# A six-layer transformer tower on one core: rows of turned maxima sent by DMA, maxima and turning a step forward, resampler shift in 64 rows

## The chip, the cores and the metric

The kernel runs on 1 core of one Trainium2 chip. The metric is device time in microseconds of one execution. Seven short attentions, six long ones and one resampler in it are touched by the change; they are one program with everything else.

## The reference, cut to what matters

B = 4, S = 256 latents of width D = 128, SC = 1601 context tokens, H = 16 heads. In order:

```
x = x + L0_xcond(ctx, LN(x), cond)     # "resampler": head width 64, keys = 1601 context + 256 latents
x = x + L0_ffn(LN(x))                  # self attention with head width 8, then a mixture of experts
x = x + L1_xcond(LN(x), cond, ctx)     # 6 layers: self attention (256 keys),
                                       # cross attention (1601 keys), feed forward; head width 8
x = x + L1_ffn(x)                      # mixture of experts
attention: scores = q @ k.T * scale;  w = softmax(scores);  out = w @ v
```

The softmax subtracts the largest score of each query. That is what the changed code is about: the kernel finds each query's maximum first, and then computes the scores a second time with the negative maximum added inside the matmul.

## The kernel before, in words

Each stage is one block in which the engines run hand-written orders and wait for each other's semaphores; an all-engine barrier (`clear`) closes a stage.

**The layers' attention** (`attention`, lines 1021 to 1274) runs 13 times: 7 times "short" (256 keys, KT = 2 key tiles) and 6 times "long" (1601 keys, KT = 13). A unit is one batch and four heads; there are 16 units, and a step is one key tile of a unit, so the short form has 32 steps and the long one 208. For each unit:

- SyncE loads K and Q parts into a ring (`kst`, `qst`, lines 1105 to 1111), five DMAs each, the last of them zeros for partitions 0 and 64 of `qst`. The ring holds 8 units in the short form and 3 in the long one.
- `max_pair`: TensorE computes scores with queries on the partitions (lines 1126, 1133), two banks each time out of a ring of three (banks 4 to 6, which the turned output shares). VectorE reduces them to maxima (1235, 1248) and, in the long form, to one negative maximum (1241). TensorE may write a pair only when the reads two banks back are done (1121).
- `turn_max` (1142): TensorE turns the negative maxima into rows 0 and 64 of a bank; ScalarE copies them with two one-partition copies straight into `qst` (1204). The bank is one of two slots that also hold the scores (`order`, `wait_slot`), so a step that follows a row in the order can't start before the step ahead of it has been exponentiated.
- `score` (1156), `Exp` of 128x1024 on ScalarE (1220), `product` with V (1169), `copy_o` of the accumulator on ScalarE (1211), `turn_o` (1179) and `normalise` on VectorE (1260, 1262).

The order is set by constants: `EARLY` is how many steps ahead of the unit before's start the maxima are taken, `TURN_AT` the step (of the unit before) at which they are turned, `pv_at` the step of each product, `COPY_AT` and `TURN_O_AT` those of the output. At one step TensorE issues score, maxima, turned maxima, turned output, products. ScalarE issues the exponential, then the row copies, then the accumulator copy.

**The resampler** (`resampler`, lines 354 to 885) has 32 units of two heads with 8 steps each. A step begins with `shift` (624): two matmuls with one row each (partitions 0 and 64) that write the negative maxima into the score banks; then the scores of bf16 copies for the maxima (608), the fp32 scores (633, written on top of the shift), helper tasks, and the products (647). The denominators are summed by GpSimd (873, 878) and VectorE (804, 809), 512 columns wide, and at the end of a unit four matmuls with ones (587) fold both halves and add over the partitions. An fp32 matmul shows as several instructions in the profile.

Of the kernel before, what the change touches and what calls it, by code (L numbers as in the profile page):

```python
# [8 lines left out]
BF16 = mybir.dt.bfloat16  # L9
U8 = mybir.dt.uint8  # L10
U32 = mybir.dt.uint32
ALU = mybir.AluOpType
# [78 lines left out]
def build_program(nc, T, out):  # L91
# [108 lines left out]
    summed1 = sem("summed1")  # L200

# [152 lines left out]
    def resampler():  # L354
# [11 lines left out]
        SUMS = NSTEP - 1  # L366
# [12 lines left out]
        ones_b = sb(st, "ones_b", [EA + 1, P], BF16)  # L379
# [6 lines left out]
        with ExitStack() as s2:  # L386
# [4 lines left out]
            with nc.Block() as block:  # L391
# [19 lines left out]
                def _(pool):  # L411
                    pool.memset(mbs[:, 1, :], 0.0).then_inc(bias_rows_made, 1)
# [5 lines left out]
                def _(dve):  # L418
                    dve.memset(ones_f[:, :], 1.0)
                    dve.memset(ones_b[:, :], 1.0)  # L420
# [42 lines left out]
        srow = sb(st, "srow", [EA + 1, 2, S], BF16)  # L463
# [71 lines left out]
        with nc.Block() as block:  # L535
# [15 lines left out]
            def _(pe):  # L551
                def aux(n):
# [29 lines left out]
                    elif kind == "sum":  # L582
                        pe.wait_ge(summed, SUMS * (x + 1))
                        pe.wait_ge(summed1, SUMS * (x + 1))
                        for t in range(2):
                            for hh in range(2):
                                mm = pe.matmul(psum[EA * hh:EA * (hh + 1), bank, 0:S], ones_f[:, :], psumm[:, x % 2, hh, t, :],
                                               start=(t == 0), stop=(t == 1))
# [23 lines left out]
                def shift(u, s):  # L612
# [10 lines left out]
                    for hh in range(2):  # L623
                        pe.matmul(psum[0:n, slot + hh, 0:len(own) * S].rearrange("p (t n) -> p t n", n=S), ones_b[EA * hh:EA * hh + 1, 0:n],
                                  srow[EA * hh:EA * hh + 1, u % 2, :].unsqueeze(1).to_broadcast([1, len(own), S]), start=True, stop=False)
# [52 lines left out]
            def _(act):  # L678
                def aux(n):
# [18 lines left out]
                    elif kind == "rows":  # L698
                        act.activation(srow[:, x % 2, :], psum[0:EA + 1, bank, 0:S], ACT.Copy).then_inc(aux_read, 1)
# [42 lines left out]
            def _(dve):  # L742
# [53 lines left out]
                def add_probs(u, s):  # L796
# [9 lines left out]
                    else:  # L806
                        dve.wait_ge(summed1, SUMS * u + s - 1)
                        to = psumm[0:n, u % 2, 1, 0:len(own), :]
                        dve.tensor_tensor(to, to, probs[0:n, g % NP, 1, 0:len(own), :], ALU.add).then_inc(summed1, 1)

# [36 lines left out]
            def _(pool):  # L847
# [13 lines left out]

                root(0)
                mask_row(0)
                for u in range(UNITS):
                    b, p = divmod(u, PAIRS)
                    for s in range(1, NSTEP):
# [8 lines left out]
                        else:  # L875
                            pool.wait_ge(summed, SUMS * u + s - 1)
                            to = psumm[0:n, u % 2, 0, 0:len(own), :]
                            pool.tensor_tensor(to, to, probs[0:n, g % NP, 0, 0:len(own), :], ALU.add).then_inc(summed, 1)  # L878
                    if b + 1 < B:
# [141 lines left out]
    def attention(bufs, NK, k_dram, v, o_tok):  # L1021


        kst, qst, probs, mp, nm, oT, rec, zeros = bufs
# [8 lines left out]
        if long:  # L1033
# [730 lines left out]
```

## Time and profile before

| what | us |
|---|---|
| median of 3 runs (lowest, highest) | 4891.28 (4879.95, 4900.07) |
| the profiled execution's own time | 4859.74 |
| its span, first to last instruction | 4857.9 |
| TensorE busy / VectorE / ScalarE / GpSimd in the span | 3796.8 / 3040.3 / 2598.5 / 707.0 |
| mean granted TensorE clock | 0.897 |

The resampler takes the first fifth of the span, the first short attention and an expert stage follow, then six layers of some 550 us each, then the last experts. Busy shares are means over stages with different limits, so the stages are read one at a time below: by windows first, then by the timeline of one unit. In a timeline row the columns are start, duration, engine, line, operation, out<-in, shapes and count; in brackets stands the idle time ahead of it and what ended it. A matmul's end is modelled, so the distance between starts is the better measure on TensorE.

### The profile page before, as it was taken

To read this page: it belongs to the slowest core of one execution; us is meant where nothing else is said; L and a number is where in the kernel's file an instruction comes from. 1 tells how busy PE (TensorE), PEld (TensorE's weight loads), DVE (VectorE), ACT (ScalarE), POOL (GpSimd) and SP (SyncE) were. 2 spreads that over 40 slices of the span, in tenths; PEclk is the share of its full clock that TensorE was granted. 3 is DMA by queue.
4 is the path that set the end of the run, shared out by engine and by line. 5 is a ranking of instruction groups with operands and counts; after the bars stand their busy time and mean duration, and the time that the engine had idled before them with its cause. 6 is when DMAs were issued, how large, how long until landed. Compare 5 with 4: busy or idle time off the path is not lost. (4 is left out here: it accounts for less than half of the span.)

```text
span 4857.9 us, 85460 instructions
## 1 busy us (share of the span) xinstructions
PE 3796.8 (78%) x32892; PEld 1748.5 (36%) x32892; DVE 3040.3 (63%) x6228; ACT 2598.5 (53%) x3527; POOL 707.0 (15%) x702
## 2 busy tenths in 40 slices
PE   5999999966865886768866787668867688658879
PEld 3555555533623223322333223322233223332236
DVE  4555555554256993579745995569935796559931
ACT  3555555525253773547743675537735576427733
POOL 2333232230013001210013000130013000130000
PEclk9999999977977997879977898779979899779979
DMA  1000000012124221232124120142123221242201
GB/s 51 4 10 4 10 4 1 1 40 74 32 62 115 50 43 52 66 89 45 29 72 115 36 48 24 57 122 49 37 63 85 64 45 32 62 115 43 50 20 31
DMA packets 238809, 236.96 MB, mean 49 GB/s; under 512 B 23438, under 2 KB 209482, under 8 KB 237258
## 3 DMA queue, kind: packets, MB, share of 16 engines
q1 hardware_dynamic: 238410, 231.48, 18.7%
q8 instruction: 269, 4.41, 0.4%
q14 instruction: 130, 1.06, 0.1%
HBM read 137.55 MB, written 93.43 MB: 48 GB/s over the span
## 5 line engine op out<-in xcount | busy, mean ns | idle before, releaser
L1220 ACT ACTIVATE probs<-psum 128x1024 f32<-128x1024 f32 x1472 | 1468.6, 1024 | 535.5 <-PE psum L1156 525.0
L1235 DVE TENSOR_REDUCE mp<-psum 128x1 f32<-128x400 f32 (+1 forms) x3072 | 1602.4, 569 | 179.9 <-PE psum L1126 152.5
L1126 PE MATMUL psum<-kst,qst 57*128 57x400 bf16 (+1 forms) x3072 | 546.8, 351 | 374.5 <-DVE mp L1235 298.3
L1169 PE MATMUL psum<-probs,v_ctx 128*9 128x256 f32 (+1 forms) x9984 | 759.6, 383 | 1.5 <-ACT probs L1220 1.5
L1156 PE MATMUL psum<-qst,kst 57*128 57x256 bf16 (+1 forms) x5888 | 599.3, 283 | 58.2 <-ACT probs L1220 46.5
L771 DVE TENSOR_REDUCE mp<-psum 128x2 f32<-128x928 f32 (+1 forms) x256 | 287.5, 1123 | 290.8 <-PE psum L608 290.7
L310 POOL TENSOR_SCALAR rstd<-mv 128x2 f32<-128x2 f32 x84 | 18.8, 224 | 2914.2 <-DVE mv L336 2913.7
L728 ACT ACTIVATE probs<-psum 128x1024 f32<-128x1024 f32 (+1 forms) x256 | 248.3, 970 | 350.0 <-PE psum L633 348.6
L1156 PEld LDWEIGHTS psum<-qst,kst 57*128 57x128 bf16 (+1 forms) x5888 | 181.4, 97 | 660.8 <-issue 414.9
L1204 ACT ACTIVATE qst<-psum 1x512 bf16<-1x512 f32 x416 | 241.3, 580 | 294.8 <-PE psum L1142 289.8
L1248 DVE TENSOR_REDUCE nm<-psum 128x2 bf16<-128x512 f32 x448 | 290.1, 693 | 163.1 <-PE psum L1133 160.8
L1126 PEld LDWEIGHTS psum<-kst,qst 57*128 57x128 bf16 x3072 | 152.9, 94 | 599.6 <-DVE mp L1235 463.0
L878 POOL TENSOR_TENSOR psumm<-psumm,probs 128x512 f32<-128x512 f32 x192 | 242.6, 1264 | 456.1 <-ACT probs L728 455.8
L647 PE MATMUL psum<-probs,vals 128*64 128x256 f32 (+1 forms) x1920 | 263.5, 393 | 0.0
L633 PE MATMUL psum<-qf,kf 64*128 64x256 f32 (+1 forms) x1920 | 254.6, 381 | 0.0
L1169 PEld LDWEIGHTS psum<-probs,v_ctx 128*9 128x9 f32 (+1 forms) x9984 | 158.4, 89 | 259.7 <-issue 151.8
L993 ACT ACTIVATE hi_layers<-tot_layers 128x400 bf16<-128x400 f32 (+2 forms) x132 | 74.3, 563 | 220.5 <-DMA k_ctx_parts<-lo_layers 119.4
L633 PEld LDWEIGHTS psum<-qf,kf 64*128 64x128 f32 (+1 forms) x1920 | 180.1, 185 | 17.7 <-issue 1.6
L935 DVE TENSOR_TENSOR rest_layers<-tot_layers,hi_layers 128x400 f32<-128x400 f32 (+2 forms) x132 | 106.2, 804 | 126.4 <-ACT hi_layers L993 125.8
L1179 PE MATMUL psum<-ident,oT 128*128 128x128 f32 x416 | 92.2, 305 | 117.5 <-ACT oT L1211 97.8
L1491 ACT ACTIVATE l_moe_h<-psum,l_moe_b 128x512 f32<-128x512 f32 x128 | 87.9, 687 | 172.9 <-PE psum L1433 172.9
L969 POOL TENSOR_TENSOR tot_layers<-mixA_layers,mixB_layers 128x400 f32<-128x400 f32 (+2 forms) x132 | 155.8, 1180 | 132.8 <-DVE mixB_layers L948 132.4
(195 smaller groups left out, 4667.1 us busy)
## 6 DMA issues: line engine op xcount, KB each, us to landing
kst<-k_ctx_parts SPq DMA_DIRECT2D x192, 350.2 KB
qst<-q_parts SPq DMA_DIRECT2D x416, 56.0 KB
k_ctx_parts<-hi_layers SPq DMA_DIRECT2D x72, 300.0 KB, 4.0
k_ctx_parts<-mid_layers SPq DMA_DIRECT2D x72, 200.0 KB, 3.5
kst<-k_self_parts SPq DMA_DIRECT2D x192, 56.0 KB
q_parts<-hi_layers SPq DMA_DIRECT2D x24, 384.0 KB, 2.6
l_moe_w<-in_L_w SPq DMA_DIRECT2D x32, 256.0 KB, 2.7
W<-in_layers SPq DMA_DIRECT2D x7, 1155.0 KB
```

The costliest lines, as they stand in the source:

```text
L633: mm = pe.matmul(psum[0:n, slot + hh, (t % 2) * S:(t % 2 + 1) * S], kf[rows, u % KR, k:k + n], qf[rows, u % QR, :], start=False, stop=(t = ...
L647: mm = pe.matmul(psum[EA * hh:EA * (hh + 1), AB, 0:S], vals[0:n, u // 2 % 2, t, at:at + EA], probs[0:n, g % NP, hh, t % 2, :], start=(t == ...
L728: act.activation(probs[0:n, g % NP, :, 0:len(own), :], psum[0:n, slot:slot + 2, 0:len(own) * S].rearrange("p h (t n) -> p h t n", n=S), AC ...
L771: dve.tensor_reduce(mp[:, w % 2, qt, :, c], psum[:, 4:6, 0:cut[c + 1] - cut[c]], op=ALU.max, axis=AX.X).then_inc(max_read, 1)
L878: pool.tensor_tensor(to, to, probs[0:n, g % NP, 0, 0:len(own), :], ALU.add).then_inc(summed, 1)
L1126: mm = pe.matmul(psum[:, bank(n + hh), 0:cut[c + 1] - cut[c]], qst[rows, r, j, qt * P:(qt + 1) * P], kst[rows, r, j, cut[c]:cut[c + 1]], s ...
L1156: mm = pe.matmul(psum[0:n, slot(("step", s)) + hh, j * S:(j + 1) * S], kst[rows, u % RING, j, k:k + n], qst[rows, u % RING, j, :], start=T ...
L1169: mm = pe.matmul(psum[VW * c:VW * c + VC, AB, 0:S], v[0:n, b, t, 4 * quad + c, :], probs[0:n, m % NP, (2 * hh + j) * S:(2 * hh + j + 1) * ...
L1204: act.activation(qst[64 * hh:64 * hh + 1, r, :, :].rearrange("p j n -> p (j n)"), psum[64 * hh:64 * hh + 1, slot(("row", u)), :], ACT.Copy ...
L1220: act.activation(probs[0:n, s % NP, :], psum[0:n, slot(("step", s)):slot(("step", s)) + 2, :].rearrange("p a n -> p (a n)"), ACT.Exp, scal ...
L1235: dve.tensor_reduce(mp[:, u % 2, 2 * j + qt, hh, c:c + 1], psum[:, bank(n + hh), 0:cut[c + 1] - cut[c]], op=ALU.max, axis=AX.X).then_inc(m ...
L1248: dve.tensor_reduce(nm[:, u % 2, 2 * j:2 * j + 2, 64 * hh:64 * hh + 1].rearrange("p q h -> p (q h)"), psum[:, bank(n + hh), :].rearrange(" ...
```

## The change

In the layers' attention, ScalarE no longer writes the two rows into `qst`. It makes one 65-partition copy of the bank into a new buffer `srow`, and SyncE sends rows 0 and 64 to `qst` by a DMA; the score of a unit's first tile waits for that DMA. SyncE first issues the loads of the whole ring, then alternates rows and loads. In the short form EARLY goes from 2 to 4, TURN_AT from 0 to -1, TURN_O_AT from 5 to 6, and the maxima of units 0 and 1 are turned ahead of the first step; in the long form EARLY goes from 4 to 5, TURN_AT from 10 to 9, TURN_O_AT from KT + 4 to KT + 3, and the doubled product of step 3 moves to step 6. ScalarE copies the accumulator ahead of the rows. In the resampler the shift's matmuls contract over 64 rows, of which one is not zero; GpSimd and VectorE add the two halves of the sums, and two of the four matmuls with ones go.

```diff
-        SUMS = NSTEP - 1
+        SUMS = NSTEP
...
-        ones_b = sb(st, "ones_b", [EA + 1, P], BF16)
+        ones_b = sb(st, "ones_b", [P, P], BF16)
...
+                    pool.memset(ones_b[:, :], 0.0).then_inc(rows_cleared, 1)
...
-                    dve.memset(ones_b[:, :], 1.0)
+                    dve.wait_ge(rows_cleared, 1)
+                    for hh in range(2):
+                        dve.memset(ones_b[EA * hh:EA * hh + 1, :], 1.0)
...
-                        for t in range(2):
-                            for hh in range(2):
-                                mm = pe.matmul(psum[EA * hh:EA * (hh + 1), bank, 0:S], ones_f[:, :], psumm[:, x % 2, hh, t, :],
-                                               start=(t == 0), stop=(t == 1))
+                        for hh in range(2):
+                            mm = pe.matmul(psum[EA * hh:EA * (hh + 1), bank, 0:S], ones_f[:, :], psumm[:, x % 2, hh, 0, :],
+                                           start=True, stop=True)
...
-                        pe.matmul(psum[0:n, slot + hh, 0:len(own) * S].rearrange("p (t n) -> p t n", n=S), ones_b[EA * hh:EA * hh + 1, 0:n],
-                                  srow[EA * hh:EA * hh + 1, u % 2, :].unsqueeze(1).to_broadcast([1, len(own), S]), start=True, stop=False)
+                        rows = slice(EA * hh, EA * (hh + 1))
+                        pe.matmul(psum[0:n, slot + hh, 0:len(own) * S].rearrange("p (t n) -> p t n", n=S), ones_b[rows, 0:n],
+                                  srow[rows, u % 2, :].unsqueeze(1).to_broadcast([EA, len(own), S]), start=True, stop=False)
...
+                    if s == NSTEP - 1:
+                        dve.wait_ge(summed1, SUMS * u + s)
+                        dve.tensor_tensor(psumm[:, u % 2, 1, 0, :], psumm[:, u % 2, 1, 0, :], psumm[:, u % 2, 1, 1, :],
+                                          ALU.add).then_inc(summed1, 1)
...
+                pool.memset(srow[:, :, :], 0.0).then_inc(rows_cleared, 1)
...
-            EARLY, TURN_AT, COPY_AT, TURN_O_AT = 4, 10, KT + 1, KT + 4
-            pv_at = [3, 3] + [t + 2 for t in range(2, KT)]
+            EARLY, TURN_AT, COPY_AT, TURN_O_AT = 5, 9, KT + 1, KT + 3
+            pv_at = [t + 3 for t in range(4)] + [t + 2 for t in range(4, KT)]
...
-            EARLY, TURN_AT, COPY_AT, TURN_O_AT = 2, 0, 4, 5
+            EARLY, TURN_AT, COPY_AT, TURN_O_AT = 4, -1, 4, 6
...
+                def rows(u):
+                    sp.wait_ge(shift_ready, u + 1)
+                    sp.dma_start(qst[0:65:64, u % RING, :, :].rearrange("p j n -> p (j n)"), srow[0:65:64, u % 2, :]).then_inc(rows_in[u % 2], 16)
+
+                for u in range(RING):
+                    load(u)
+                for u in range(UNITS):
+                    rows(u)
+                    if u >= ROWS_AHEAD and u - ROWS_AHEAD + RING < UNITS:
+                        load(u - ROWS_AHEAD + RING)
...
-                        pe.wait_ge(shift_ready, 2 * u + 2)
+                        pe.wait_ge(rows_in[u % 2], 16 * (u // 2 + 1))
...
-                    r = u % RING
-                    for hh in range(2):
-                        act.activation(qst[64 * hh:64 * hh + 1, r, :, :].rearrange("p j n -> p (j n)"),
-                                       psum[64 * hh:64 * hh + 1, slot(("row", u)), :], ACT.Copy).then_inc(shift_ready, 1)
+                    wait(act, rows_in[u % 2], 16 * (u // 2))
+                    act.activation(srow[:, u % 2, :], psum[0:65, slot(("row", u)), :], ACT.Copy).then_inc(shift_ready, 1)
...
+                    if s in copy_at:
+                        copy_o(copy_at[s])
                     if s in turn_at:
                         rows(turn_at[s])
-                    if s in copy_at:
-                        copy_o(copy_at[s])
```

ROWS_AHEAD is 1 in the long form and 2 in the short one.

## Rows read from the trace of the kernel before

**Rows 1.** The page, engines: busy time, share of the span, instructions.
```profile
PE 3796.8 (78%) x32892; PEld 1748.5 (36%) x32892; DVE 3040.3 (63%) x6228; ACT 2598.5 (53%) x3527; POOL 707.0 (15%) x702
```

**Rows 2.** Windows of the resampler, the first short attention and the first long one.
```profile
core 0: us, PE busy (x) PEld busy (x) DVE busy (x) ACT busy (x) POOL busy (x), PEclk, DMA share, GB/s
80.00:1027.00 947.00, 933.26 (x6077) 488.10 (x6077) 524.29 (x717) 491.64 (x755) 306.32 (x239) 1.00 0.02 5
1077.00:1162.00 85.00, 56.43 (x606) 24.54 (x606) 48.19 (x95) 54.43 (x80) 0.00 (x0) 0.81 0.16 45
1530.00:1854.00 324.00, 259.27 (x3104) 84.23 (x3104) 274.57 (x560) 226.49 (x256) 0.00 (x0) 0.94 0.21 43
```

**Rows 3.** Timeline of TensorE in one unit of the resampler.
```profile
750.21 0.39 PE L624 MATMUL psum<-srow,ones_b 1*128 1x512 bf16 x2
...
750.53 0.37 PE L608 MATMUL psum<-kb,qb 64*128 64x464 bf16 x2
...
750.74 1.03 PE L633 MATMUL psum<-qf,kf 64*128 64x256 f32 x8
...
751.69 1.04 PE L575 MATMUL psum<-cT,wkT 128*128 128x464 f32 x2
...
773.83 0.59 PE L633 MATMUL psum<-qf,kf 64*65 64x256 f32 x4
...
774.35 1.05 PE L575 MATMUL psum<-cT,wkT 128*128 128x465 f32 x2
```

**Rows 4.** Timeline of one unit of a short attention (second layer stage).
```profile
1951.99 1.18 ACT L1204 ACTIVATE qst<-psum 1x512 bf16<-1x512 f32 x2
...
1953.47 1.02 ACT L1220 ACTIVATE probs<-psum 128x1024 f32<-128x1024 f32 x1
...
1953.63 0.44 PE L1179 MATMUL psum<-ident,oT 128*128 128x128 f32 x2 [0.87 <-ACT oT L1211]
...
1954.00 1.05 PE L1169 MATMUL psum<-probs,v_self 128*9 128x256 f32 x16
...
1954.98 0.39 PE L1156 MATMUL psum<-qst,kst 57*128 57x256 bf16 x4
...
1955.21 0.38 PE L1133 MATMUL psum<-kst,qst 57*128 57x256 bf16 x4
...
1955.42 1.02 ACT L1220 ACTIVATE probs<-psum 128x1024 f32<-128x1024 f32 x1 [0.92 <-PE psum L1156]
...
1955.52 0.41 PE L1142 MATMUL psum<-ident_b,nm 128*65 128x128 bf16 x4
...
1955.64 1.30 DVE L1248 TENSOR_REDUCE nm<-psum 128x2 bf16<-128x512 f32 x2 [0.93 <-PE psum L1133]
```

**Rows 5.** Timeline of the same short attention's start: SyncE's DMAs, TensorE.
```profile
1930.83 0.54 SPq L1111 DMA_DIRECT2D qst<-zeros  x1
...
1932.42 0.61 PE L1133 MATMUL psum<-kst,qst 57*128 57x256 bf16 x4 [10.40 <-DMA qst<-zeros]
...
1938.26 0.64 PE L1156 MATMUL psum<-qst,kst 57*128 57x256 bf16 x4
...
1947.75 0.84 SPq L1109 DMA_DIRECT2D kst<-k_self_parts  x1
```

**Rows 6.** Timeline of the same stage: a fall of the clock, and the last accumulator copy.
```profile
1962.69 1.68 PE L1169 MATMUL psum<-probs,v_self 128*9 128x256 f32 x16
...
1964.31 0.61 PE L1156 MATMUL psum<-qst,kst 57*128 57x256 bf16 x4
...
2014.95 0.38 ACT L1211 ACTIVATE oT<-psum 128x256 f32<-128x256 f32 x1 [2.08 <-PE psum L1169]
```

**Rows 7.** Timeline of one unit of the long attention: TensorE at the turn, VectorE's waits.
```profile
1636.34 7.40 DVE L1235 TENSOR_REDUCE mp<-psum 128x1 f32<-128x401 f32 x14 [0.46 <-PE psum L1126]
...
1653.12 0.41 PE L1142 MATMUL psum<-ident_b,nm 128*65 128x128 bf16 x4
...
1653.46 0.62 PE L1169 MATMUL psum<-probs,v_ctx 128*9 128x256 f32 x8
...
1654.74 7.39 DVE L1235 TENSOR_REDUCE mp<-psum 128x1 f32<-128x401 f32 x14 [0.46 <-PE psum L1126]
...
1662.55 2.08 DVE L1235 TENSOR_REDUCE mp<-psum 128x1 f32<-128x400 f32 x4 [0.42 <-PE psum L1126]
...
1665.25 4.19 DVE L1235 TENSOR_REDUCE mp<-psum 128x1 f32<-128x400 f32 x8 [0.25 <-PE psum L1126]
```

More of the change, by code:

```diff
@@ L200, in build_program @@
     summed1 = sem("summed1")
+    rows_cleared = sem("rows_cleared")
+    rows_in = [sem("rows_in0"), sem("rows_in1")]
     with nc.Block() as block:
@@ L462, in resampler @@
         nm = sb(st, "nm", [P, 2, QT, EA + 1], BF16)
-        srow = sb(st, "srow", [EA + 1, 2, S], BF16)
+        srow = sb(st, "srow", [P, 2, S], BF16)
         yraw = sb(st, "yraw", [P, 2, S])
@@ L698, in aux @@
                     elif kind == "rows":
-                        act.activation(srow[:, x % 2, :], psum[0:EA + 1, bank, 0:S], ACT.Copy).then_inc(aux_read, 1)
+                        if x == 0:
+                            act.wait_ge(rows_cleared, 1)
+                        act.activation(srow[0:EA + 1, x % 2, :], psum[0:EA + 1, bank, 0:S], ACT.Copy).then_inc(aux_read, 1)
                     elif kind == "sum":
@@ L878, in _ @@
                             pool.tensor_tensor(to, to, probs[0:n, g % NP, 0, 0:len(own), :], ALU.add).then_inc(summed, 1)
+                        if s == NSTEP - 1:
+                            pool.wait_ge(summed, SUMS * u + s)
+                            pool.tensor_tensor(psumm[:, u % 2, 0, 0, :], psumm[:, u % 2, 0, 0, :], psumm[:, u % 2, 0, 1, :],
+                                               ALU.add).then_inc(summed, 1)
                     if b + 1 < B:
@@ L1021, in attention @@
     def attention(bufs, NK, k_dram, v, o_tok):
-        kst, qst, probs, mp, nm, oT, rec, zeros = bufs
+        kst, qst, probs, mp, nm, oT, rec, zeros, srow = bufs
         KTS = key_tiles(NK)
@@ L1057, in attention @@
                 pv_steps[KT * u + pv_at[t]].append((u, t))
-        turn_at = {KT * (u - 1) + TURN_AT: u for u in range(1, UNITS)}
+        turn_at = {KT * (u - 1) + TURN_AT: u for u in range(1, UNITS) if KT * (u - 1) + TURN_AT >= 0}
+        turn_first = [u for u in range(UNITS) if u not in turn_at.values()]
         copy_at = {KT * u + COPY_AT: u for u in range(UNITS)}
         turn_o_at = {KT * u + TURN_O_AT: u for u in range(UNITS)}
-        order = [("row", 0)]
+        order = [("row", u) for u in turn_first]
         for s in range(STEPS):
@@ L1089, in wait_slot @@
                 if kind == "row":
-                    eng.wait_ge(shift_ready, 2 * (n + 1))
+                    eng.wait_ge(shift_ready, n + 1)
                 else:
@@ L1096, in attention @@
         LOADS = 5
+        ROWS_AHEAD = 1 if long else 2
         with nc.Block() as block:
@@ L1100, in _, with load @@
             def _(sp):
-                for u in range(UNITS):
+                def load(u):
                     r, (b, quad) = u % RING, divmod(u, QUADS)
@@ L1111, in _ @@
                     sp.dma_start(qst[0:65:64, r, :, :].rearrange("p j n -> p (j n)"), zeros[0:65:64, :]).then_inc(loads, 16)
+                def rows(u):
[7 more added lines that the diff above has]
+                        load(u - ROWS_AHEAD + RING)
+                for h in range(2):
+                    sp.wait_ge(rows_in[h], 16 * (UNITS // 2))
             @block.tensor
@@ L1182, in _ @@
                 for u, g in max_first:
-                    if u == 1 and g == 0:
-                        turn_max(0)
+                    if g == 0 and u - 1 in turn_first:
+                        turn_max(u - 1)
                     max_pair(u, g)
+                for u in turn_first:
+                    if ("max", u + 1, 0) not in [("max", *x) for x in max_first]:
+                        turn_max(u)
                 for s in range(LAST + 1):
@@ L1211, in copy_o @@
                     act.activation(oT[:, u % 2, :], psum[:, AB, 0:S], ACT.Copy).then_inc(o_copied, 1)
-                rows(0)
+                for u in turn_first:
+                    rows(u)
                 for s in range(LAST + 1):
@@ L1549, in build_program @@
     zeros = sb(st, "zeros", [65, 2 * S], BF16)
-    bufs = (kst, qst, probs, mp, nm, oT, rec, zeros)
+    srow = sb(st, "srow8", [65, 2, 2 * S], BF16)
+    bufs = (kst, qst, probs, mp, nm, oT, rec, zeros, srow)
     def operand_buffers(st, tag):
```

## The prediction

> **What bounds the kernel now.** I read the page's engine shares first: TensorE leads with 78%, but no engine is full over the span [rows 1], so the stages have different limits. The windows show three of them [rows 2]. In the resampler TensorE is busy 933 of 947 us at full clock: whatever leaves TensorE there leaves the time. In a short attention nobody is full (TensorE 56, ScalarE 54, VectorE 48 of 85 us) and the clock is at 0.81: a chain of waits sets the pace. In the long one VectorE has 275 of 324 us, TensorE 259. The timelines of one unit then give each stage's loop. All durations are from the profiled execution (4859.7 us, span 4857.9), which lies 0.65% under the median of the three runs, 4891.3; I work out a difference from its rows and subtract it from that median.
>
> **Resampler.** Two savings, both on the engine that sets its end.
>
> The shift: from its start to the start of the next matmul pair, TensorE takes 750.53 - 750.21 = 0.32 us for 512 columns, while the pair of 464 columns behind it, which has 64 rows like its successor, takes 0.21 us [rows 3]. Scaled to 512 columns that is 0.23. The 0.09 us left over I take for the passage from 1-row to 64-row operands, and the change removes that passage: 32 x 8 = 256 steps x 0.09 = 23 us. Bounds: 0, if 64 rows cost what 1 row costs with the gap, and 256 x 0.11 (0.32 - 0.21) = 28.
>
> The sums: per unit 4 fp32 matmuls (8 instructions) become 2 (4 instructions). An 8-instruction fp32 group of the same width takes 751.69 - 750.74 = 0.95 us, a 4-instruction one 774.35 - 773.83 = 0.52 [rows 3]. Saved: 0.43 x 32 = 14 us. Added: one 256-column add each on GpSimd and VectorE per unit. They have 306 and 524 busy us in 947 [rows 2]; the sum is taken two steps into the next unit, some 7 us after the adds can start, so they cost nothing; if that cover were gone, about a microsecond per unit. The two memsets of the shift's buffers lie in front of statistics that take longer.
>
> Some saved time will meet a wait for a helper's copy: 2 us off. Resampler: -(23 + 14 - 2) = -35.
>
> **Short attention, start (7 times).** The new SyncE order puts the loads of all 8 ring units ahead of the first row. Today the ninth load starts at 1947.75, so that is where row 0 is issued. A like DMA (zeros, two partitions) issued at 1930.83 let TensorE start at 1932.42, 1.59 us later. So score 0 starts at 1947.75 + 1.59 = 1949.34, against 1938.26 now: **+11.1 us** [rows 5]. The third unit's maxima, now ahead of score 0 in TensorE's order, hide in that wait.
>
> **Short attention, one unit.** Now the loop is: accumulator copy, turned output at 1953.63, products 1954.00, score 1954.98, exponential 1955.42, two row copies (1.2), copy again: 4.35 us by the starts of the turned output. ScalarE waits 0.92 in it [rows 4]. The change cuts it in two places: turn_o comes a whole unit after its copy, and the rows' 1.2 become about 0.6 (one copy of 65 partitions and 512 columns instead of two of 1 x 512, 0.59 each). ScalarE then needs 2 x 1.02 for the exponentials, 0.28 for the copy (1.48 from the first row copy to the next exponential, less 1.2) and 0.6: 2.9 us. What is late next is the ring of three maxima banks. From the odd step's maxima pair: 0.31 to the turned maxima (1955.21 to 1955.52), 0.34 to the products (1653.12 to 1653.46), 0.98 for them to the score, 0.23 to the even pair, 0.43 until VectorE starts on it (1955.21 to 1955.64), 1.30 for its two reductions, and some 0.05, an estimate, until TensorE may write the next pair [rows 4, 7]. Sum: 3.64 us, 0.71 less than 4.35.
>
> The row transfer in that loop: copied 1.45 us after the odd pair, landing about 1.7 later at 3.2; its score comes one unit and 1.6 us after the pair, at 5.3. Two microseconds to spare. SyncE issues one row (0.5) and five loads per unit; from the first unit's zeros to the ninth load lie seven units of loads and the zeros' 0.54, so a unit of loads is 2.34 us [rows 5]. That is 2.84 of 3.64 us: the queue keeps up, by little. What stands behind the new waits: on TensorE the next maxima pair and the products, and so VectorE; on SyncE the loads, which are needed nine steps later.
>
> **Short attention, sum for one stage.** Score 0 at 1949.34; two units at low clock, the first without products (an estimate: 2 x 3.85, what the reductions, 2.6, and half a unit's matmuls take), 7.7 us, to 1957.0; eleven units of 3.64, one of them at the low clock (+1.7): 41.7, to 1998.7; three units without maxima or row copies on ScalarE's pace of 2 x 1.02 + 0.28 + 0.35 for a score: 8.0; then the last copies and products, which no longer stand behind turned outputs, 2.2 (0.38 + 1.05 + 0.38 and the semaphores between them, an estimate): 2008.9. Clock falls like the one in the middle of the stage, where the products took 1.62 us to the next score instead of 0.98 [rows 6], occur five times in the stage by its timeline; I put in three, at 0.9 us: 2011.6. Now the last copy ends at 2015.33 [rows 6]. So -4 us a stage, seven stages **-27** (bounds: no falls of the clock and a clock that is up at once -60; five falls and two more units at the low clock +5). Nearly all the pace won pays for the start.
>
> **Long attention (6 times).** A unit takes 18.4 us (the wait behind the turn comes at 1636.34 and at 1654.74). VectorE's 32 reductions start 0.52 apart (7.39 us for 14), and it waits three times: 0.46 behind the turn, 0.42 behind the doubled product, 0.25 behind the turned output [rows 7]. The change moves all three, one step ahead or to step 6, and removes none: the score behind a row still waits for the exponential ahead of it, and a doubled product still keeps TensorE off the next pair. What goes is 0.1 us per unit, in which a score waited for the two row copies, and the last row's 0.6 us: 16 x 0.1 + 0.6 = 2 us a stage, **-12** in all. Bounds: -30 (half of the 0.25 wait falls too) and +12 (a score late at the stage's start, two more pairs being ahead of it). The row's DMA has four steps, over 4 us; the loads ahead of it in the queue were issued nine steps earlier.
>
> **Sum:** -35 - 27 - 12 = -74 us; 4891 - 74 = 4817 us (-1.5%).
>
> **Rivals.**
> (a) *The shift's rows buy nothing.* The 0.09 us could be the cost of a group's first weights and not of the passage. For: the row behind the shift always is that of another operand. Against: the pair behind it has other weights than its successor too, and takes 0.21. Then 4817 + 23 = 4840. The Trainium skill (TensorE: Matmul & The Clock Gate, section on why this matters for your kernels) has a matmul of few contraction rows take the time of a full one, by which this edit alone would be idle. Its page TensorEngine Tiling (Array Packing), Key Properties, says that changing the tiling mode drains the engine; the distance of 0.32 against 0.21 agrees with that.
> (b) *The clock gives the pace back.* In the short stage TensorE's clock already falls five times by its timeline [rows 6]; if the hole of some 9 us at the start and more falls cost 4 us a stage, short is 0: 4817 + 27 = 4844.
> (c) *More is won.* With denser work the clock does not fall: short -60; a wait in the long stage shrinks: -30; 4891 - 125 = 4766. For: the loop of 3.64 us has TensorE busy nearly throughout. Against: the falls come today in the middle of steady units, in which TensorE works for 3.4 of 4.35 us.
> (d) *Slower: the row's round trip sets the short unit.* The score of a unit waits for ScalarE's copy, SyncE's queue and the landing. It decides from the point where copy to landing takes longer than one unit's pace plus 0.2 us: 3.8 us at the new pace. The row could stand behind the 2.34 us of loads on SyncE and behind their data. At 4.5 us of round trip the unit is back at 4.35, and the start's 11.1 us remains: 7 x 11.1 = +78, less 35 and 12: 4891 + 31 = 4922. Against: 1.59 us measured behind four loads [rows 5].
> (e) *The change doesn't do what it says*: the rows reach the queue as written, but if ScalarE's 65-partition copy or the earlier turning meets a slot still in use, the short unit loses its 0.7 us only in part: within 0.5% of before.
>
> **How the numbers follow.** A difference under 0.5% (24 us) is about what a measurement of this kernel can't tell from none. Chances: forecast 0.48 (4785 to 4850), (a) 0.14, (b) 0.12, (c) 0.14, (d) 0.06, (e) 0.06. Faster by over 0.5% (under 4867): forecast, (a), (c), most of (b): 0.82. Slower: (d): 0.06. Same: 0.12. The range leaves out (d), (e) and the far end of (c): 4768 to 4868.
>
> **What would show it.** Right: the shift's start to its successor's 0.23 us and 4 instructions of ones matmuls per unit; the resampler's end some 35 us earlier. In a short stage, first score 20 us after the first load instead of 9, units of about 3.65 us, stage 4 us shorter. In the long one 18.3 us per unit, VectorE's three waits still there. Wrong: short units over 4 us, or a first-tile score that waits for the rows' DMA inside the stage; a shift still 0.32 us; long units under 18 us.

## The result, and the profile after

The changed kernel takes 4857.2 us (median of ten runs, 4849.8 to 4872.5) where the one before takes 4891.9 (ten runs, 4880.0 to 4901.9): ratio 0.993 (0.9917 to 0.9944), 35 us less. The time is inside the range, but 74 us less were forecast. Two of the three stages gave what was expected of them or more; the third, where 12 us were to be saved, lost 45 to 56.

| what | before | after |
|---|---|---|
| the profiled execution's own time, us | 4859.7 | 4861.3 |
| its span, us | 4857.9 | 4859.3 |
| mean granted TensorE clock (1.00 is full speed) | 0.897 | 0.885 |
| first short attention's first load, us | 1077.9 | 1044.6 |
| a short attention, first load to last accumulator copy, mean of 7 | 84.5 | 79.1 |
| a long attention, the same, mean of 6 | 323.0 | 332.3 |

The two profiled executions are equally long although the medians differ by 35 us: that of before was 32 us under its median. Stages are therefore compared one by one here, and the two kernels were run and profiled once more (below). The page's engines [rows 1] after:

```profile
PE 3773.0 (78%) x32764; PEld 1717.2 (35%) x32764; DVE 3044.3 (63%) x6261; ACT 2497.3 (51%) x3319; POOL 731.4 (15%) x736
```

128 TensorE instructions fewer are the sums' (32 x 4). ScalarE lost 208 of the 416 row copies and 101 busy us. None of that says where the time went.

**The resampler** did what the text said. TensorE's timeline after, in the stretch of [rows 3]:

```profile
752.72 0.39 PE L629 MATMUL psum<-srow,ones_b 64*128 64x512 bf16 x2
752.94 0.36 PE L612 MATMUL psum<-kb,qb 64*128 64x464 bf16 x2
...
762.47 0.60 PE L591 MATMUL psum<-psumm,ones_f 128*64 128x256 f32 x4
763.00 0.39 PE L629 MATMUL psum<-srow,ones_b 64*128 64x512 bf16 x2
...
766.37 0.39 PE L629 MATMUL psum<-srow,ones_b 64*128 64x512 bf16 x2
766.93 0.37 PE L612 MATMUL psum<-kb,qb 64*128 64x465 bf16 x2 [0.17 <-DVE mp L778]
```

The shift's start to that of the next pair is 0.22 us (0.32 before), the sum's group 0.53 for 4 instructions. The last two rows are the wait for a helper into which some of the saved time was to run: 0.34 us more than usual between these starts.

**The short attention** has the late start and the faster unit of the forecast. Timeline of SyncE, TensorE and ScalarE at the start of the second layer stage's, after:

```profile
1899.01 0.34 SPq L1127 DMA_DIRECT2D kst<-k_self_parts  x1
...
1910.75 0.59 ACT L1237 ACTIVATE srow<-psum 65x512 bf16<-65x512 f32 x1 [3.44 <-PE psum L1173]
...
1917.40 0.49 SPq L1129 DMA_DIRECT2D qst<-zeros  x1
1917.94 5.67 SPq L1133 DMA_DIRECT2D qst<-srow  x3
...
1919.47 0.61 PE L1187 MATMUL psum<-qst,kst 57*128 57x256 bf16 x4 [6.81 <-DMA qst<-srow]
```

The second unit's row was copied at 1910.75 (the first unit's earlier still), yet no row leaves before 1917.94, right behind the fortieth load. The first score follows 1.53 us later (1.59 was taken), 20.5 us after the first load; before, the same distance was 9.1 (1929.12 to 1938.26). One unit in the middle, all engines:

```profile
1934.94 1.02 ACT L1253 ACTIVATE probs<-psum 128x1024 f32<-128x1024 f32 x1 [0.72 <-PE psum L1187]
...
1936.51 0.39 PE L1164 MATMUL psum<-kst,qst 57*128 57x256 bf16 x4 [0.70 <-DVE nm L1281]
...
1937.28 0.59 ACT L1237 ACTIVATE srow<-psum 65x512 bf16<-65x512 f32 x1
1937.90 0.47 SPq L1133 DMA_DIRECT2D qst<-srow  x1
...
1938.59 1.02 ACT L1253 ACTIVATE probs<-psum 128x1024 f32<-128x1024 f32 x1 [0.72 <-PE psum L1187]
```

A unit takes 3.65 us (1934.94 to 1938.59). What is late is what was named: TensorE waits 0.70 for the read of a maxima bank. The row leaves at 1937.90; its score comes at 1941.81, 3.9 us later, and doesn't wait for it.

The clock changed too. Over 85 us from the first load the first short attention has 0.82, against 0.81 in [rows 2], but that mean takes in the longer start, which runs at the lower level. Windows of the second layer stage's loop, before and then after:

```profile
1946.00:2014.00 68.00, 49.30 (x530) 21.35 (x526) 37.63 (x79) 46.73 (x69) 0.00 (x0) 0.83 0.11 32
1930.00:1978.00 48.00, 38.75 (x498) 16.92 (x490) 31.92 (x71) 36.53 (x54) 0.00 (x0) 1.00 0.11 31
```

Before, the clock of this stage goes from 1.00 down to 0.50 four times behind its first exponential; after, it never does. From first exponential to last copy the seven stages have 0.84 before and 0.92 after in the mean. The four runs with the old short form (before, e1, e4, e12) have 3.7 to 4.4 such falls a stage, the ten with the new one none. No run separates which of the short form's edits ended them.

**The long attention** is where the forecast breaks. VectorE's timeline after, to be set beside [rows 7]; it shows a slow unit and part of a later quick one:

```profile
1559.64 9.47 DVE L1268 TENSOR_REDUCE mp<-psum 128x1 f32<-128x401 f32 x18 [0.46 <-PE psum L1157]
...
1570.66 1.06 DVE L1268 TENSOR_REDUCE mp<-psum 128x1 f32<-128x400 f32 x2 [1.18 <-PE psum L1157]
...
1574.45 1.06 DVE L1268 TENSOR_REDUCE mp<-psum 128x1 f32<-128x401 f32 x2 [0.42 <-PE psum L1157]
...
1579.21 1.06 DVE L1268 TENSOR_REDUCE mp<-psum 128x1 f32<-128x401 f32 x2 [0.46 <-PE psum L1157]
...
1608.98 3.14 DVE L1268 TENSOR_REDUCE mp<-psum 128x1 f32<-128x400 f32 x6 [0.25 <-PE psum L1157]
1612.55 1.06 DVE L1268 TENSOR_REDUCE mp<-psum 128x1 f32<-128x401 f32 x2 [0.42 <-PE psum L1157]
```

The three waits of 0.46, 0.42 and 0.25 are there, as expected. But in the slow unit the wait behind the turned output is 1.18. The windows of three units in a row, from ScalarE's exponential to the same one a unit later, tell them apart:

```profile
core 0: us, PE busy (x) PEld busy (x) DVE busy (x) ACT busy (x) POOL busy (x), PEclk, DMA share, GB/s
...
1539.67:1557.96 18.29, 15.53 (x196) 5.19 (x194) 17.09 (x36) 13.86 (x15) 0.00 (x0) 1.00 0.23 48
1557.96:1577.52 19.56, 16.92 (x196) 5.35 (x194) 17.14 (x36) 13.85 (x15) 0.00 (x0) 0.91 0.21 44
1577.52:1597.33 19.81, 17.05 (x196) 5.34 (x194) 17.11 (x36) 13.86 (x15) 0.00 (x0) 0.91 0.21 44
```

The first is the unit of the forecast, 18.29 us at clock 1.00. The other two have the same instructions, the same work on VectorE and ScalarE, and a granted clock of 0.91; they cost 1.3 and 1.5 us more. The long stages have 5 to 9 such falls each, 40 in the 96 units of the six; before there was none. One-microsecond windows and TensorE's timeline show the place:

```profile
1566.00:1567.00 1.00, 0.49 (x6) 0.10 (x2) 1.00 (x3) 1.00 (x2) 0.00 (x0) 1.00 0.81 134
1567.00:1568.00 1.00, 0.46 (x2) 0.10 (x2) 0.97 (x2) 0.81 (x1) 0.00 (x0) 0.82 0.06 9
1568.00:1569.00 1.00, 0.90 (x8) 0.41 (x10) 0.95 (x2) 0.00 (x0) 0.00 (x0) 0.50 0.00 0
1569.00:1570.00 1.00, 1.00 (x12) 0.27 (x6) 0.45 (x3) 0.00 (x0) 0.00 (x0) 0.50 0.07 16
1570.00:1571.00 1.00, 1.00 (x14) 0.15 (x10) 0.34 (x1) 0.67 (x1) 0.00 (x0) 0.50 0.00 0
1571.00:1572.00 1.00, 1.00 (x18) 0.33 (x14) 0.79 (x3) 0.60 (x2) 0.00 (x0) 0.98 0.00 0
```

```profile
1565.76 0.39 PE L1187 MATMUL psum<-qst,kst 57*128 57x256 bf16 x4
1566.53 0.34 PE L1157 MATMUL psum<-kst,qst 57*128 57x400 bf16 x2 [0.38 <-DVE mp L1268]
1567.54 0.47 PE L1157 MATMUL psum<-kst,qst 57*128 57x401 bf16 x2 [0.67 <-DVE mp L1268]
1568.12 0.66 PE L1210 MATMUL psum<-ident,oT 128*128 128x128 f32 x2
1568.70 1.04 PE L1200 MATMUL psum<-probs,v_ctx 128*9 128x256 f32 x8
1569.68 0.61 PE L1187 MATMUL psum<-qst,kst 57*128 57x256 bf16 x4
```

From the last product of step 1 until 1568.1 TensorE has little: step 2 has no product (neither before nor after the change), and step 3 opens with two pairs of maxima, each behind a read of its bank, and then the turned output. TensorE is busy 0.49 and 0.46 of two microseconds; then the granted clock is 0.50, its lower level of 1.2 GHz, until 1571. The product that a unit at clock 1.00 does in 0.56 us takes 0.98 to the next score, and VectorE and ScalarE wait behind it. These falls are what the change brought to the long stage: from its first exponential on the clock is 0.95 after, 0.99 before (next section). Which of the units falls isn't to be seen in the unit: the one at 1605 has the same gaps and stays at 1.00.

A smaller part of the loss lies ahead of the loop. Windows of the stage's start, first load to first exponential, before and then after:

```profile
1530.30:1563.10 32.80, 11.59 (x50) 2.78 (x50) 21.74 (x43) 1.17 (x2) 0.00 (x0) 0.50 0.40 77
1489.80:1525.00 35.20, 12.65 (x54) 2.98 (x54) 23.89 (x47) 0.59 (x1) 0.00 (x0) 0.50 0.36 71
```

With EARLY at 5 two more pairs of maxima come ahead of the first score: VectorE has four more reductions, 2.15 busy us, and the first exponential is 2.4 us later, in the mean of the six stages too (35.2 against 32.8). So of the 9.3 us that a long stage lost, 2.4 are the start and 6.9 the loop.

### The profile page after: what moved, and what is told of

It reads as the page before. It is cut to its first block and busy times, and to the rows that moved or that the text cites. A ratio compares the mean times of both kernels' runs of the same rounds, so it can differ in the third digit from the quotient of the medians.

```text
span 4859.3 us, 85480 instructions
## 1 busy us (share of the span) xinstructions
PE 3773.0 (78%) x32764; PEld 1717.2 (35%) x32764; DVE 3044.3 (63%) x6261; ACT 2497.3 (51%) x3319; POOL 731.4 (15%) x736
## 5 line engine op out<-in xcount | busy, mean ns | idle before, releaser
L1253 ACT ACTIVATE probs<-psum 128x1024 f32<-128x1024 f32 x1472 | 1489.0, 1027 | 637.6 <-PE psum L1187 626.0
L1157 PE MATMUL psum<-kst,qst 57*128 57x400 bf16 (+1 forms) x3072 | 562.7, 362 | 379.4 <-DVE mp L1268 302.6
L1200 PE MATMUL psum<-probs,v_ctx 128*9 128x256 f32 (+1 forms) x9984 | 791.0, 397 | 1.6 <-ACT probs L1253 1.6
L1187 PE MATMUL psum<-qst,kst 57*128 57x256 bf16 (+1 forms) x5888 | 609.4, 287 | 54.4 <-DMA qst<-srow 47.1
L1237 ACT ACTIVATE srow<-psum 65x512 bf16<-65x512 f32 x208 | 122.7, 590 | 327.2 <-PE psum L1173 318.5
L1164 PE MATMUL psum<-kst,qst 57*128 57x256 bf16 x896 | 104.8, 320 | 144.7 <-DVE nm L1281 74.5
```

The lines of the kernel that those rows point to most:

```text
L1157: mm = pe.matmul(psum[:, bank(n + hh), 0:cut[c + 1] - cut[c]], qst[rows, r, j, qt * P:(qt + 1) * P], kst[rows, r, j, cut[c]:cut[c + 1]], s ...
L1187: mm = pe.matmul(psum[0:n, slot(("step", s)) + hh, j * S:(j + 1) * S], kst[rows, u % RING, j, k:k + n], qst[rows, u % RING, j, :], start=T ...
L1200: mm = pe.matmul(psum[VW * c:VW * c + VC, AB, 0:S], v[0:n, b, t, 4 * quad + c, :], probs[0:n, m % NP, (2 * hh + j) * S:(2 * hh + j + 1) * ...
L1253: act.activation(probs[0:n, s % NP, :], psum[0:n, slot(("step", s)):slot(("step", s)) + 2, :].rearrange("p a n -> p (a n)"), ACT.Exp, scal ...
```

## The experiments

Stage lengths (first load to last accumulator copy) are means over the 7 short or 6 long stages of the profiled execution; "exp" is the time from a long stage's first load to its first exponential and "falls" the number of times that the granted clock goes down to 0.50 behind that exponential, both as means of the six long stages; "clock" is the granted clock of the first long attention from its first exponential to its last accumulator copy. The change itself has 35.2 and 6.7, the kernel before 32.8 and 0.

| run | us | ratio (95%) | short | long | exp, long | falls | clock, long |
|---|---|---|---|---|---|---|---|
| e1 before again | 4871.0 | 1.0007 (0.9993 to 1.0021) | 85.3 | 323.8 | 32.9 | 0 | 0.99 |
| e11 change again | 4832.4 | 0.9925 (0.9896 to 0.9953) | 79.2 | 331.2 | 35.4 | 6.0 | 0.96 |
| e4 resampler alone | 4826.8 | 0.9904 (0.9880 to 0.9927) | 84.9 | 323.2 | 32.7 | 0 | 0.99 |
| e12 shift alone | 4850.2 | 0.9959 (0.9945 to 0.9972) | 84.7 | 323.2 | 32.8 | 0 | 0.99 |
| e2 long order back | 4771.7 | 0.9795 (0.9773 to 0.9818) | 79.2 | 320.9 | 32.7 | 0 | 0.99 |
| e3 products back | 4842.8 | 0.9935 (0.9910 to 0.9959) | 79.7 | 333.3 | 35.2 | 7.2 | 0.94 |
| e5 turned output back | 4792.7 | 0.9844 (0.9828 to 0.9860) | 79.5 | 323.4 | 35.3 | 0.7 | 0.98 |
| e6 maxima back | 4782.7 | 0.9821 (0.9805 to 0.9838) | 79.4 | 323.1 | 32.8 | 0 | 0.98 |
| e7 a product each step | 4773.8 | 0.9808 (0.9792 to 0.9825) | 79.2 | 321.8 | 35.2 | 0 | 0.99 |
| e8 e2 and e7 | 4763.9 | 0.9785 (0.9768 to 0.9801) | 79.1 | 319.7 | 32.8 | 0 | 0.99 |
| e9 four loads first | 4792.4 | 0.9841 (0.9815 to 0.9868) | 72.3 | 333.3 | 35.3 | 7.2 | 0.95 |
| e10 e8 and e9 | 4719.2 | 0.9692 (0.9669 to 0.9715) | 72.3 | 319.8 | 33.1 | 0 | 0.99 |

**e1, the kernel before, unchanged**: is before's profiled execution a fair one to subtract from?

> The kernel before, once more, for a second profile. Theory P (the profiled execution of before was a lucky one, some 32 us under its median, and its long stages or its clock look otherwise in most executions): ratio 1.00, but a span near 4889 and a clock near 0.885, with the 30 us in the long stages (some 328 us each instead of 323). Rival Q (the profile is typical, and the two kernels' traces differ as their times do): span near 4858 again, clock 0.897.

Its profile lies 5 us under its median, not 32, and has the same stages within 0.8 us. So the stage lengths of [rows 2] hold, and theory P's long stages of 328 us are not there. But this chip runs the kernel in 4871 us and the first one in 4892, so e1 says nothing of where the first chip's other executions were slower; what made those 32 us stays open.

**e2, the long form's order as before**, all else as changed:

```diff
-            EARLY, TURN_AT, COPY_AT, TURN_O_AT = 5, 9, KT + 1, KT + 3
-            pv_at = [t + 3 for t in range(4)] + [t + 2 for t in range(4, KT)]
+            EARLY, TURN_AT, COPY_AT, TURN_O_AT = 4, 10, KT + 1, KT + 4
+            pv_at = [3, 3] + [t + 2 for t in range(2, KT)]
```

> The changed kernel with the long form's order of before (EARLY 4, TURN_AT 10, TURN_O_AT KT + 4, doubled product at step 3); the rows still go by DMA. Theory C (in the changed long stage TensorE is thinly used at steps 2 and 3, the granted clock falls there in about every second unit, and that costs 9 us a stage): the falls go, long stages 323 us instead of 332, clock 0.99 in them, time 50 to 56 us under the changed kernel (about 4804, ratio 0.982). Rival R (the row's DMA or the single copy slows the long stage): long stages stay at 330 or more, ratio 0.993.

The long stage is 320.9 us, 2.1 to 2.9 less than before, where the forecast had 2. The falls are gone, and so is the later start. The loss sits in the order alone, not in the row's DMA, its new buffer or the copies' order, which e2 keeps. It also gives the price of a fall: from the first exponential on, the change's long stage takes 297.1 us and e2's 288.1, so 6.7 falls cost 9.0 us, 1.35 each, as in the two slow units above. The gain over before is 100 us (0.0205 x 4872), about three times that of the change.

**e3, only the products back** (the diff's `pv_at` line alone, the rest as changed):

> The changed kernel with the products of the long form alone put back (two at step 3, one at each later step); maxima, turning and turned output stay a step forward. Theory C with the doubled product as the cause (it fills TensorE where it otherwise waits for the maxima banks): as e2, long stages 323 to 325, ratio 0.982 to 0.984. Rival S (it is the turned output or the doubled maxima at step 3 that thin TensorE out, whatever the products do): long stages still 328 or more, ratio 0.99 or above.

333.3 us, with 7.2 falls a stage: with maxima and turned output moved, putting the double product back changes nothing. Rival S stands.

**e4, the changed resampler, everything else as before** (`resampler()` of the changed kernel, and its one new semaphore):

> The kernel before with the resampler's edits alone (shift in 64 rows, two matmuls with ones less). By the traces the resampler ends 33 us earlier and nothing else changes: ratio 0.9932 (-33 us). If the stages behind it lose part of that (clock), ratio 0.995 or more.

The first short stage begins at 1044.3, as in the changed kernel. By the traces that is 33 us; timed it is 47 (0.0096 x 4872), with an interval of 36 to 58; the spans of e1's and e4's profiled executions, from the same chip, are 37 apart. The trace decides on the stage; the rest of the timed gain is not accounted for.

**e5, only the turned output back to step 4** and **e6, only the maxima and their turning back**:

```diff
# e5
-            EARLY, TURN_AT, COPY_AT, TURN_O_AT = 5, 9, KT + 1, KT + 3
+            EARLY, TURN_AT, COPY_AT, TURN_O_AT = 5, 9, KT + 1, KT + 4
# e6
+            EARLY, TURN_AT, COPY_AT, TURN_O_AT = 4, 10, KT + 1, KT + 3
```

> The changed kernel with TURN_O_AT of the long form at KT + 4 again; maxima (EARLY 5, TURN_AT 9) and products as changed. Theory T (the granted clock falls because the step without a product, step 2, now stands right ahead of the step with two pairs of maxima, step 3, in which TensorE waits for banks; it doesn't matter where the turned output is): long stages stay at 330 to 334, ratio about 0.993. Rival U (the turned output at step 3 thins TensorE out): long stages 321 to 324, ratio 0.980.

> The mirror of it: EARLY 4 and TURN_AT 10 again in the long form, turned output (KT + 3) and products (doubled at step 6) as changed. Theory T: the two pairs are at step 4 again, a step of its own with one pair stands between it and the empty step 2; clock 0.98 or more in the long stages, 321 to 324 us each, ratio 0.980. Rival U: 330 or more, ratio 0.993.

Each alone brings the stage back to 323.4 and 323.1 and the clock to 0.98. The falls go in e6 and all but go in e5: four in the 96 units of the six stages, where the change has 40. So neither is the culprit by itself, and each theory that named one part falls in that form: it takes two pairs of maxima and the turned output together in the step behind the empty one. e6 moves the turning of the maxima back along with them, and no run moves the turning alone. VectorE's waits in e6 are the usual 0.25, 0.42 and 0.46. e5 is the sharper of the two, since TensorE there has both waits for a bank in step 3, as in the change, and only the turned output behind them is gone:

```profile
1636.85 0.34 PE L1157 MATMUL psum<-kst,qst 57*128 57x400 bf16 x2 [0.38 <-DVE mp L1268]
1637.87 0.35 PE L1157 MATMUL psum<-kst,qst 57*128 57x401 bf16 x2 [0.67 <-DVE mp L1268]
1638.14 0.62 PE L1200 MATMUL psum<-probs,v_ctx 128*9 128x256 f32 x8
```

**e7, the empty step filled**, maxima and turned output as changed:

```diff
-            pv_at = [t + 3 for t in range(4)] + [t + 2 for t in range(4, KT)]
+            pv_at = [t + 2 for t in range(KT)]
```

> The changed kernel with pv_at = t + 2 for every tile of the long form: one product at each step, none doubled, step 2 not empty; maxima, turning and turned output as changed. Theory T: no empty step, so the clock stays up although the two pairs are at step 3, and VectorE's wait of 0.42 us behind the doubled product goes as well: units near 18.0, long stages 314 to 320, ratio 0.975. Rival V (it is the waits of the doubled maxima alone, at step 3, that let the clock fall): long stages 326 or more, ratio 0.985 or above. The first product at step 2 could also wait for the accumulator's copy of step 1; then over 322.

321.8 us, clock 0.99, no falls. The third way to undo the fall leaves everything that was moved where the change put it, and gives TensorE a product (0.56 us) in step 2 instead of a second one in step 6. It does not keep TensorE's waits as they were: the product delays the first pair of step 3 until its bank is read, so that the wait of 0.38 is gone and only the second one stands:

```profile
1620.06 0.33 PE L1157 MATMUL psum<-kst,qst 57*128 57x400 bf16 x2
1621.07 0.35 PE L1157 MATMUL psum<-kst,qst 57*128 57x401 bf16 x2 [0.68 <-DVE mp L1268]
```

So rival V (the waits alone) is not answered by this run but by e5, where both waits stand and the falls all but go. The stage came out 2 us above what was expected, 314 to 320. The later start of 2.4 us is still in it, and the wait of 0.42 behind a double product went, but one of 0.28 stands in its place:

```profile
1612.84 7.31 DVE L1268 TENSOR_REDUCE mp<-psum 128x1 f32<-128x401 f32 x14 [0.46 <-PE psum L1157]
1620.43 2.08 DVE L1268 TENSOR_REDUCE mp<-psum 128x1 f32<-128x400 f32 x4 [0.28 <-PE psum L1157]
...
1623.13 4.19 DVE L1268 TENSOR_REDUCE mp<-psum 128x1 f32<-128x400 f32 x8 [0.25 <-PE psum L1157]
```

**e8, both**: e2's order with e7's `pv_at`.

> As e2 (the long form's maxima, turning and turned output of before), with pv_at = t + 2 for every tile. If VectorE's wait behind the doubled product (0.42 us a unit) was really that product's, it goes: 15 x 0.42 = 6 us a long stage, 315 against 321 in e2, ratio 0.972. If VectorE is late again elsewhere, 320, ratio 0.979.

319.7 where 315 was expected: 1.2 us less than e2, not 6. The wait shrinks to 0.28, as in e7, and doesn't vanish. Behind their first exponentials e7 and e8 take the same 286.6 and 286.8 us; the 2.1 us between the two stages are the start.

**e9, the short form's rows no longer behind the whole ring**, the rest as changed:

```diff
-                for u in range(RING):
+                FIRST = RING if long else 4
+                for u in range(FIRST):
                     load(u)
                 for u in range(UNITS):
                     rows(u)
-                    if u >= ROWS_AHEAD and u - ROWS_AHEAD + RING < UNITS:
-                        load(u - ROWS_AHEAD + RING)
+                    w = u - ROWS_AHEAD + RING if long else u + FIRST
+                    if w >= FIRST and w < UNITS:
+                        load(w)
```

> The changed kernel, but in the short form SyncE issues the loads of four units ahead of the first row instead of all eight, and one load after each row. Theory F (the first score waits for the row only because eight units of loads, 18.7 us, stand ahead of it on SyncE): first exponential 13.5 us after the stage's first load instead of 21.0, short stages 72 us instead of 79.1, 7 x 7 = 49 us less than the changed kernel, long stages unchanged. Rival G (the loads then come too late for the maxima three units on, or the rows stand behind them on the queue, since a unit's loads and row take 2.84 us of its 3.65): short stages 76 or more.

SyncE's timeline at the start of the same stage as above:

```profile
1881.06 0.34 SPq L1127 DMA_DIRECT2D kst<-k_self_parts  x1
...
1890.12 0.49 SPq L1129 DMA_DIRECT2D qst<-zeros  x1
1890.66 0.47 SPq L1133 DMA_DIRECT2D qst<-srow  x1
1891.17 0.42 SPq L1127 DMA_DIRECT2D kst<-k_self_parts  x1
```

The first row leaves 9.6 us after the first load instead of 18.9; in the mean of the seven stages the first exponential comes after 14.1 us instead of 21.0 (13.5 was expected), and a stage is 72.3 us, 6.9 less. The start was the queue's, and the short stage could give 12 us instead of 5. Timed, e9 is 40 us under e11, not 49: its long stages, which the edit leaves alone, have 7.2 falls instead of 6.0 and are 2 us longer each.

**e10, e8 and e9 together**, the best version here:

> The best parts together: the changed kernel with the long form's maxima, turning and turned output of before, one product at each step, and four units of loads ahead of the first row in the short form. From e8 (4763.9, ratio 0.9785) and, if theory F holds, 49 us less: 4715, ratio 0.969. If F fails, 0.978.

4719.2 us (4714.4 to 4724.0), 149 us less than before. The window of its first long attention, from the first exponential on:

```profile
1505.00:1791.00 286.00, 246.34 (x3052) 79.38 (x3052) 252.19 (x516) 221.13 (x238) 0.00 (x0) 0.99 0.18 40
```

Against the changed kernel's

```profile
1525.00:1822.00 297.00, 255.69 (x3050) 81.56 (x3048) 250.47 (x513) 219.73 (x239) 0.00 (x0) 0.95 0.18 38
```

TensorE has the same 3050 instructions and 9 busy us less. At 0.99 of 286 us and 0.95 of 297 the granted clock comes to much the same in both, 283 and 282 us: what the change's stage has more is what the clock took.

**e11, the change again**, beside e9 and e10's runs of before:

> The changed kernel itself beside the others on this chip. If the falls of the clock in its long stages are the kernel's and not that execution's: long stages near 332 us and clock near 0.95 in them again, ratio 0.990 to 0.995. The stretches between a short and a long stage, 81 us in its first trace against 77 in all others, with a higher share of the DMA engines (0.59 against 0.54), should be 77 here if that was the first chip's memory.

Ratio 0.9925, as in the first comparison. Its profile and e1's can be subtracted, which the first two could not: spans 4864.2 to 4828.6, -35.6 us. That is -34.9 until the first short attention, 7 x (79.18 - 85.29) = -42.8, 6 x (331.23 - 323.76) = +44.8, and -2.7 in all the rest. In the first pair the stages give -33.3 - 38 + 56 = -15 against +1.4: the rest, mostly the six stretches from a short attention to the long one behind it (80 to 82 us after, 76 to 79 before), held some 17 more. e11 has 76 to 78 there, so that belongs to that execution and not to the change.

**e12, the shift's 64 rows alone**, with the sums as before:

```diff
# against e4
-        SUMS = NSTEP
+        SUMS = NSTEP - 1
-                        for hh in range(2):
-                            mm = pe.matmul(psum[EA * hh:EA * (hh + 1), bank, 0:S], ones_f[:, :], psumm[:, x % 2, hh, 0, :],
-                                           start=True, stop=True)
+                        for t in range(2):
+                            for hh in range(2):
+                                mm = pe.matmul(psum[EA * hh:EA * (hh + 1), bank, 0:S], ones_f[:, :], psumm[:, x % 2, hh, t, :],
+                                               start=(t == 0), stop=(t == 1))
```

> The kernel before with the shift of 64 rows alone (the sums and their four matmuls as before). Forecast of the prediction: 0.09 us a step, 23 us (first short attention's load at 1055 instead of 1078), shift start to the next pair's start 0.23 us. Rival (a) of the prediction, that the rows buy nothing: load at 1078, still 0.32.

The first short stage begins at 1057.3: 20.5 us from the shift (1077.8 - 1057.3; timed 0.0041 x 4868 = 20), and 13.0 more from the sums (e4's 1044.3). The group of ones matmuls here, TensorE's timeline:

```profile
771.64 1.03 PE L591 MATMUL psum<-psumm,ones_f 128*64 128x256 f32 x8
772.61 0.39 PE L629 MATMUL psum<-srow,ones_b 64*128 64x512 bf16 x2
```

0.97 us for 8 instructions against 0.53 for 4: 0.44 x 32 = 14.

## Why the prediction was right in part, and where it failed

**Resampler: right.** -35 forecast, -33.3 and -34.9 measured. The passage between a 1-row and a 64-row operand (0.09 us) was the right reading of [rows 3]: 23 us forecast for it, 20.5 measured; the sums 14, 13.0 measured. Rival (a), that the rows buy nothing, falls. The Trainium skill (TensorEngine Tiling (Array Packing), Key Properties) has a switch of the tiling mode drain the engine. The trace agrees in so far as the 0.32 us are 0.22 with 64 rows on both sides; no run here shows the drain itself.

**Short attention: the start and the unit right, the falls of the clock mis-sized.** Start +11.1 forecast; the first exponential came 11.1 us later (20.96 against 9.82, means of 7). Unit 3.64 forecast, 3.65 measured. Stage -4 forecast, -5.4 and -6.1 measured, so -38 to -43 in all and not -27. The term that was off is the clock: the sum put in three falls, 2.7 us a stage, and there were none. Without them its own working gives -6.4 a stage, -45. Rival (d), the row's round trip, falls: the page puts 47 us of idle before the score down to that DMA, 6.8 at each of the seven starts, none inside a stage. Rival (b), that more falls of the clock eat the pace, is out. Of rival (c) the first half came true, with denser work the clock of the short stage does not fall; its -60 also wanted a clock that is up at once, and in the second layer stage it came up only 10 us after the first score (1929.4 against 1919.47).

**Long attention: this step failed.** The text said that the change "moves all three" waits "and removes none", and gave a stage -2 us, with bounds of -30 and +12 for all six. It measured +9.3 (+7.5 in e11 against e1), +45 to +56 in all, far outside. As a count of waits it was correct: the waits are there, and the undisturbed unit is 18.29 us. Two things are missing from the sum. The later start stood only in the upper bound, as part of +12; it measured 2.4 us a stage, +14 in all. The larger one is the clock, which the text put at nothing for this stage without a reason: where the moved pieces land relative to the empty step 2 was not looked at, and a fall of the clock was weighed for the short stage alone. The runs show in its place that an empty step, two pairs of maxima and the turned output in a row leave TensorE half busy for two microseconds, that the granted clock then falls to 0.50 for some three, in 36 to 43 of 96 units, at some 1.35 us each or 9 us a stage, and that moving any one of the pieces (e5, e6, e7) ends it, but for four falls in e5. So +2.4 for the start, +9.0 for the falls and -2.1 for what was forecast make the +9.3. With the old order (e2) the rest of the forecast holds: 320.9 us a long stage, -2.1 to -2.9, and ratio 0.9795.

Rule and rows meet here too. The Trainium skill (TensorE: Matmul & The Clock Gate, "A second HAM failure mode: psum-queue depth-cycling") tells of a kernel in which cycling through accumulator banks makes TensorE pause between groups so often that its clock goes up and down. The waits of 0.38 and 0.67 us for maxima banks ahead of the fall at 1567 are such pauses, and some 1.35 us is what one fall cost here. But the same waits stand without a fall in the kernel before and in e2, and almost without one in e5. So in this kernel the pauses alone are not enough, and the question to ask ahead of the prediction was what the new order puts around them.

**The sum.** -35 -27 -12 = -74 forecast; by the later pair of traces -35 -43 +45 -3 = -36, by the runs -34 to -36. The largest error is the long stage's, 57 to 68 us too low; the short stage's, 11 to 16 us the other way, hides part of it.

## What to carry to other kernels

When a piece of a hand-written order is moved, count not only the waits but how much TensorE has to do between them, step by step: a step without a product next to one that is full of waits for banks can cost a fall of the clock in nearly every second pass, and one 0.56 us product moved into it gave back 10 us of 332. It can also go the other way: the short form's new order ended its falls. A stage's mean clock of 0.99 says that the present order is safe, not how far it is from the edge; after such a change compare the granted clock of the stage before the waits. And a small DMA that work is waiting for should not be queued behind a ring's worth of prefetches: letting the row pass after four units of loads instead of eight gave 6.9 us per short stage.

## What the runs showed of the hardware that was not expected

- Of units with the same instructions and the same gaps some keep the clock of 1.00 and some fall to 0.50 for about three microseconds (19.6 to 19.8 us against 18.29). What decides between them was not found.
- Filling the empty step (e7) and taking the pieces away from it (e5, e6) do the same for the clock: 0.98 to 0.99 against 0.94 to 0.96 in the four runs that keep all three (the change, e3, e9, e11).
- One execution of the kernel before lay 32 us under the median of its runs, with attention stages within 0.8 us of those of another chip's profile. So a profile's own time was not a good base here for a difference of 0.7%; the stages of two profiles were a better one, though the stretches between stages differed by some 17 us in all in one pair and not in the other.
